# Folding the query and key projections of the second attention into one product made on the chip

**Profile.** How to read it: one execution, slowest core, us unless ns; L and a number is a source line. 1 busy time by engine, 2 the same in 40 slices (tenths; PEclk the granted TensorE clock), 3 DMA queues, 4 the chain that set the end, 5 groups by cost and what they waited for, 6 DMA issues and landing times.

```text
span 959.1 us, 17280 instructions
## 1 busy us (share of the span) xinstructions
PE 878.1 (92%) x4244; PEld 644.0 (67%) x4245; DVE 491.6 (51%) x1258; ACT 351.6 (37%) x746; POOL 341.5 (36%) x477
## 2 busy tenths in 40 slices
PE   4899999999999987878999679999999999999984
PEld 1456666666656555657888568788787877877763
DVE  2656666766666666684334333363347333543350
ACT  2433333333333325211223233463357334543441
POOL 1000000000000000016565625767566755665542
PEclk9999999999999998799999989999999999999998
DMA  9966666666556650511112355687669856785633
GB/s 347 369 230 251 256 247 258 253 247 226 219 219 230 229 220 22 187 45 45 60 50 66 104 213 97 123 235 175 109 145 266 224 108 109 202 195 108 106 58 45
DMA packets 42198, 165.44 MB, mean 172 GB/s; under 512 B 7872, under 2 KB 8128, under 8 KB 35392
## 3 DMA queue, kind: packets, MB, share of 16 engines
q1 hardware_dynamic: 23104, 125.26, 35.8%
q0 software_dynamic: 19072, 39.93, 22.1%
HBM read 131.98 MB, written 33.18 MB: 172 GB/s over the span
## 4 chain that ended last, share of the span: by engine, by line
PE 67%; DMA 12%; issue 7%; POOL 6%; DVE 4%; ACT 2%; DVEq 1%; ACTq 0%; POOLq 0%; SPq 0%
PE psQ L1437 10%; PE psR L1437 9%; PE psO L1437 8%; PE psS L1336 6%; PE psO L1343 6%; PE psA L1317 5%; PE psQ L1329 5%; POOL list_dram L570 5%; PE psO L1329 5%; PE psR L1329 5%; DMA list_dram<-entry_st,addr_st 4%; DMA out_dram<-acc,idxs 3%; PE psB L1317 2%; DMA ctxT_sb<-in_ctxT_dram 2%; PE psO L1411 2%
## 5 line engine op out<-in xcount | busy, mean ns | idle before, releaser
L1437 PE MATMUL psQ<-wts,xh 128*128 (+1 forms) x432 | 141.9, 410 | 15.6 <-issue 8.1
L519 POOL TENSOR_TENSOR rstd<-veps,minus_half 128x1 f32<-128x1 f32 x48 | 26.3, 549 | 352.8 <-DVE veps L895 352.8
L1437 PE MATMUL psR<-wts,xh 128*128 (+1 forms) x432 | 140.3, 406 | 3.4 <-DVE wts L1281 1.9
L1437 PE MATMUL psO<-wts,h_hi_T 128*128 (+1 forms) x432 | 133.7, 391 | 4.1 <-DVE h_lo_T L1009 4.1
L598 POOL DMA_INDIRECT out_dram<-acc,idxs x76 | 122.0, 1605 | 38.7 <-POOL idxg L591 21.4
L1009 DVE TENSOR_TENSOR h_lo_T<-psB,h_hi_T 128x256 fp32r<-128x256 f32 x108 | 45.7, 423 | 129.6 <-ACT h_hi_T L768 129.6
L1437 PEld LDWEIGHTS psQ<-wts,xh 128*128 128x128 f32 x432 | 79.3, 193 | 34.6 <-issue 19.5
L1437 PEld LDWEIGHTS psO<-wts,h_hi_T 128*128 128x128 f32 x432 | 81.2, 188 | 21.7 <-DVE h_lo_T L1009 3.2
L1437 PEld LDWEIGHTS psR<-wts,xh 128*128 128x128 f32 x432 | 78.3, 191 | 19.2 <-issue 5.4
L1437 PE MATMUL psQ<-wts,xl 128*128 (+1 forms) x216 | 86.0, 398 | 0.0
L1437 PE MATMUL psR<-wts,xl 128*128 (+1 forms) x216 | 85.5, 396 | 0.0
(11 more groups left out here) (196 smaller groups left out, 1472.5 us busy)
## 6 DMA issues: line engine op xcount, KB each, us to landing
ctxT_sb<-in_ctxT_dram SPq DMA_DIRECT2D x16, 2048.0 KB, 7.9
ctx_sb<-in_ctx_dram SPq DMA_DIRECT2D x16, 2048.0 KB, 7.7
raw<-in_ew_dram SPq DMA_DIRECT2D x16, 1536.0 KB, 6.7
acc<-in_x_dram SPq DMA_DIRECT2D x16, 256.0 KB, 8.0
mask_sb<-in_mask_dram SPq DMA_DIRECT2D x32, 128.0 KB, 3.0
xn_dram<-xn SPq DMA_DIRECT2D x16, 256.0 KB, 4.3
xT_dram<-xT SPq DMA_DIRECT2D x16, 256.0 KB, 3.0
xraw<-xT_dram SPq DMA_DIRECT2D x16, 256.0 KB, 2.7
```

Source lines behind the costliest of these rows:

```text
L1437: ins = pe.matmul(ps[:], a[:, c], w(c), start=first and k == 0, stop=last and k == 3 * chunks - 1)
```

**Old kernel.**

- time, median of 3 runs: 963.53 us (958.74 to 967.21)
- profiled execution: time, span: 960.78 us, 959.1 us
- TensorE (PE) matmul busy: 878.1 us, 92%
- VectorE (DVE) busy: 491.6 us, 51%
- ScalarE (ACT) busy: 351.6 us, 37%
- GpSimd (POOL) busy: 341.5 us, 36%
- moved by DMA: 165.44 MB, mean 172 GB/s

**Computes.**

```python
x = x + xattn(layernorm(x), ctx, ctx, mask)      # 32 sequences: 64 queries, 512 keys, width 512
x = x + attn(layernorm(x), Wq, bq, Wk, bk, Wv, bv)
x = x + moe(layernorm(x), router, e_bias, gate, up, down, shared gate/up/down)

def attn(x, ...):                                # the second attention, 64 x 64 per sequence, causal
    q = x @ Wq.T + bq;  k = x @ Wk.T + bk;  v = x @ Wv.T + bv
    s = where(causal, -inf, q @ k.T) / sqrt(512)
    return softmax(s) @ v

def route(x2d, ...):                             # 16 experts in 4 groups; 2 groups, then 4 experts kept
    scores = sigmoid(x2d @ router.T);  sc = scores + e_bias
    group_scores = sum(top_k(sc per group, 2))
    masked = where(expert's group is among the 2 best, sc, 0)
    tidx = top_k(masked, 4);  tw = scores[tidx] / (sum(scores[tidx]) + 1e-20) * 2.5
```

**Modification.** The scores of the second attention are (x Wq' + bq)(x Wk' + bk)'. They are now computed as (x M + b)x' plus one number per row and a constant, with M = Wq' Wk / sqrt(512) made on the chip at the start of the kernel, so that k is no longer projected or transposed. The routing ranks come from `max` and `max_index`, the routing weights are computed once for all tiles, the row sum of the first norm is taken on ScalarE, the mask is turned into a bias once and kept in DRAM, and the scaled, masked scores and their maximum come from one instruction.

```diff
 # --- start, TensorE: Wq and Wk are transposed on the chip, then multiplied
+def weight_transposes(loaded, n, banks, freed):
+    pe.wait_ge(loaded, 16)
+    for ec in range(DC):
+        ...
+        for c in range(DC):
+            last = pe.transpose(banks[ec][:, c * P:(c + 1) * P], w_raw[:, n, c, ec * P:(ec + 1) * P], ident[:])
+        last.then_inc(wT_done, 1)
+def qk_product(dc):
+    for ec in range(DC):
+        last = pe.matmul(qk_banks[dc][:], wq_rows[:, ec, dc * P:(dc + 1) * P], wk_rows[:, ec], start=(ec == 0), stop=(ec == DC - 1))
+    last.then_inc(qk_done, 1)
+def folded_bias(n, ps, cols, rows_of):
+    for ec in range(DC):
+        last = pe.matmul(ps[:], cols[:, ec], rows_of[:, ec], start=(ec == 0), stop=(ec == DC - 1))
+    last.then_inc(folded_done, 1)
 pe.wait_ge(ident_ready, 1)
+weight_transposes(wq_loaded, 0, wq_banks, False)
 pe.wait_ge(xn1_ready, 1)
 transposes(psB, xn1, DC, xT1_done)
+weight_transposes(wk_loaded, 1, wk_banks, True)
+pe.wait_ge(bias_loaded, 16)
+for n in range(2):
+    pe.wait_ge(wq_rows_ready, 2 + n)
+    transposes(bias_banks[n], bias_sb[:, n], DC, wT_done)
 ...
+qk_product(0)
+qk_product(1)
 pe.wait_ge(ctxT_loaded, 16)
 pe.wait_ge(xT1_ready, 1)
 scores(0, range(DC)).then_inc(S1_done, 1)
+qk_product(2)
+pe.wait_ge(bias_cols_ready, 1)
+qk_product(3)
+pe.wait_ge(bias_cols_ready, 2)
+folded_bias(0, psO2, bq_cols, wk_rows)
+pe.wait_ge(qk_lo_ready, 1)
+folded_bias(1, psS2, bk_cols, wq_rows)
+pe.wait_ge(qk_lo_ready, 2)
 pe_iter(0, True, False, False, True)
 # --- start, ScalarE and VectorE: copies to SBUF, and the split of the product in hi and lo
+act.copy(wq_rows[:, ec], wq_banks[ec][:]).then_inc(wq_rows_ready, 1)
+dve.tensor_copy(wk_rows[:, ec], wk_banks[ec][:]).then_inc(wk_rows_ready, 1)
+act.activation(w_hi[:, 0, dc], qk_banks[dc][:], ACT.Copy, scale=SCALE).then_inc(qk_hi_ready, 1)
+dve.scalar_tensor_tensor(out=w_lo[:, 0, dc], in0=qk_banks[dc][:], scalar=SCALE, in1=w_hi[:, 0, dc].bitcast(F32), op0=ALU.mult, op1=ALU.subtract)
 # --- start, SyncE: order of the loads
 load_x_tile(0)
-load_mask(0)
+sp.dma_start(mask_raw, mask).then_inc(mask_raw_loaded, 16)
+sp.dma_start(w_raw[:, 0], WT[0]...);  sp.dma_start(w_raw[:, 1], WT[1]...)
+sp.wait_ge(mask_rows_ready, 1)
+sp.dma_start(mask_dram, mask_rows).then_inc(mask_stored, 16)
+sp.dma_start(bias_sb[:]..., bqkv...).then_inc(bias_loaded, 16)
 load_ctxT(0)
-load_ctx(0)
 sp.wait_ge(x_loaded, 16)
 load_x_tile(1)
+sp.wait_ge(mask_stored, 16)
+load_mask(0)
+load_ctx(0)
 # --- every tile, TensorE (pe_iter)
 if B:
     pe.wait_ge(xT2h_ready, j + 1)
-    project(psQ, 2, j, v_done)
     project(psR, 0, j, q_done)
+    project(psQ, 1, j, v_done)
+if A:
+    pe.wait_ge(p1_ready, i + 1)
+    transposes(psA, prob1, KC, p1T_done)
 if C:
+    if B:
+        pe.wait_ge(xT2f_ready, j + 1)
     pe.wait_ge(xn3_ready, i - 1)
-    transposes(psA, xn3, DC, xT3_done)
+    transposes(xT3_bank(i), xn3, DC, xT3_done)
 if B:
     if not (type(j) is int and j == 0):
         pe.wait_ge(x2_ready, j)
-    project(psO2, 1, j, k_done)
-if A: ... transposes(psA, prob1, KC, p1T_done)
-if B: ... transposes(psB, qkv[:, 0], DC, qT_done)
+    pe.wait_ge(q_ready, j + 1)
+    transposes(psO2, qkv[:, 0], DC, qT_done)
+if A: ... pv(range(KC // 2))
 if C: ... logits
-if B: ... transposes(psA, qkv[:, 1], DC, kT_done)
-if A: ... pv(range(KC // 2))
 ...
-        last = pe.matmul(psS2[:, 0:P], qT[:, c], kT[:, c], start=(c == 0), stop=(c == DC - 1))
+        last = pe.matmul(psS2[:, 0:P], qT[:, c], xT2f[:, c], start=(c == 0), stop=(c == DC - 1))
 # --- every tile, ScalarE
+act.activation(sum_junk[:], acc[:, tile], ACT.Copy, accum_out=rowsum[0][:]).then_inc(sum1, 1)
-act.copy(kT[:]..., psA[:]).then_inc(kT_ready, 1)
+act.copy(xT2f[:].rearrange("p c n -> p (c n)"), psB[:]).then_inc(xT2f_ready, 1)
 # --- every tile, VectorE
-dve.tensor_reduce(out=rowsum[0][:], in_=row(j), axis=AX.X, op=ALU.add).then_inc(sum1, 1)
-dve.tensor_scalar(mask_bias[:], mask_sb[:], 0, NEG, ALU.is_equal, ALU.mult).then_inc(mask_bias_ready, 1)
-dve.scalar_tensor_tensor(out=s1[:], in0=psS[:], scalar=SCALE, in1=mask_bias[:], op0=ALU.mult, op1=ALU.add)
-dve.tensor_reduce(out=nmax1[:], in_=s1[:], axis=AX.X, op=ALU.max, negate=True)
+dve.tensor_tensor_reduce(out=s1[:], in0=psS[:], in1=mask_bias[:], scale=-SCALE, scalar=3e38, op0=ALU.add, op1=ALU.min, accum_out=nmax1[:])
-bias_step(1, psO2, k_done, k_ready)
+dve.tensor_tensor_reduce(out=xg_junk[:], in0=xn2[:], in1=bias_sb[:, 1], scale=1.0, scalar=0.0, op0=ALU.mult, op1=ALU.add, accum_out=row_bias[:])
-dve.scalar_tensor_tensor(out=s2[:], in0=psS2[:, 0:P], scalar=SCALE, in1=causal[:], op0=ALU.mult, op1=ALU.add)
+dve.scalar_tensor_tensor(out=s2[:], in0=psS2[:, 0:P], scalar=row_bias[:], in1=causal[:], op0=ALU.add, op1=ALU.add)
 # --- routing, VectorE: 16 steps a tile, were 24
-route_ranks(j): expert_above, expert_tied (128x256 comparisons), rank_all, sel_all
-route_weights(j): tw_raw, tw_den, tw_inv, tw_all
+step(dve.max(out=top[:], in_=masked[:]))
+step(dve.max_index(out=top_at[:], in_max=top[:], in_values=masked[:]))
+step(tt(picks, top_at[:, 0:K]..., iota_e[:]..., ALU.is_equal))
+step(dve.tensor_reduce(out=tile_row(sel_all, j), in_=picks.rearrange("p k e -> p e k"), axis=AX.X, op=ALU.add))
+def finals_weights():      # once for all tiles, in the shared experts' stage: five steps
+    ...
```

More of the change, by code:

```diff
@@ L104, in perceiver_block @@
         group_rank = sb("group_rank", [P, G])
-        group_in = sb("group_in", [P, G])
+        group_gap = sb("group_gap", [P, G, G])
+        iota_e = sb("iota_e", [P, E])
         masked = sb("masked", [P, E])
[L107 to L112, removed]
+        top = sb("top", [P, 8])
+        top_at = sb("top_at", [P, 8], mybir.dt.uint32)
+        tw_sum = sb("tw_sum", [P, NT])
+        tw_inv = sb("tw_inv", [P, NT])
         ident = sb("ident", [P, P])
@@ L156, in perceiver_block @@
         rinv2 = sb("rinv2", [P, 1], stack=phase1)
+        row_bias = sb("row_bias", [P, 1], stack=phase1)
+        bias_dot = sb("bias_dot", [P, 1], stack=phase1)
+        spare_col = sb("spare_col", [P, 1], stack=phase1)
+        bq_cols, bk_cols = qT, xT2f
+        mask_raw, mask_rows = mask_bias[0:B, :].bitcast(I32), xg_junk[0:B, 0:TK]
         psA = psum("psA")
@@ L168, in perceiver_block, with xT3_bank @@
         phase1.close()
+        wq_banks = [psQ, psR, psO2, psS2]
+        wk_banks = [psA, psO, psS, psQ]
+        bias_banks = [psR, psO2]
+        qk_banks = [psS2, psA, psQ, psR]
+        def xT3_bank(i):
+            return psA if type(i) is int and i == NT + 1 else psB
         y_rows = acc[:, 0:YR]
@@ L259, in perceiver_block @@
         ident_ready = sem("ident_ready")
-        w_hi_ready = sem("w_hi_ready")
-        w_lo_ready = sem("w_lo_ready")
-        mask_bias_ready = sem("mask_bias_ready")
+        mask_raw_loaded = sem("mask_raw_loaded")
+        mask_rows_ready = sem("mask_rows_ready")
+        mask_stored = sem("mask_stored")
+        wT_done = sem("wT_done")
+        wq_rows_ready = sem("wq_rows_ready")
+        wk_rows_ready = sem("wk_rows_ready")
+        bias_cols_ready = sem("bias_cols_ready")
+        qk_done = sem("qk_done")
+        qk_hi_ready = sem("qk_hi_ready")
+        qk_lo_ready = sem("qk_lo_ready")
+        folded_done = sem("folded_done")
+        folded_ready = sem("folded_ready")
+        bias_dot_ready = sem("bias_dot_ready")
+        v_hi_ready = sem("v_hi_ready")
+        v_lo_ready = sem("v_lo_ready")
+        xT2f_ready = sem("xT2f_ready")
+        row_bias_ready = sem("row_bias_ready")
         s1_ready = sem("s1_ready")
-        nmax1_ready = sem("nmax1_ready")
+        spare_written = sem("spare_written")
         v_ready = sem("v_ready")
         q_ready = sem("q_ready")
-        k_ready = sem("k_ready")
         x1_ready = sem("x1_ready")
@@ L371, in load_mask @@
                 for h in range(2):
-                    src = mask[bass.ds(2 * j + h, 1), :].to_broadcast([TQ, TK])
-                    sp.dma_start(mask_sb[h * TQ:(h + 1) * TQ, :], src).then_inc(mask_loaded, 16)
+                    src = mask_dram[bass.ds(2 * j + h, 1), :].to_broadcast([TQ, TK])
+                    sp.dma_start(mask_bias[h * TQ:(h + 1) * TQ, :], src).then_inc(mask_loaded, 16)
             def load_ctxT(j):
@@ L422, in sp_iter @@
                     sp.dma_start(xT3_dram[bass.ds(i - 2, 1)].rearrange("o p d -> p (o d)"), xT3[:].rearrange("p c n -> p (c n)")).then_inc(xT3_stored, 16)
-                if nxt2 and not first:
-                    sp.wait_ge(mask_bias_ready, i + 2)
-                    load_mask(i + 2)
+                if nxt and not first:
+                    sp.wait_ge(s1_ready, i + 1)
+                    load_mask(i + 1)
                 if nxt and not first:
@@ L683, in _, with square_step, sum_step @@
         def _(act):
-            def square_step(n, j):
+            def square_step(n, j, wait=True):
                 mean, sq = ((mean1, sq1), (mean2, sq2), (mean3, sq3))[n]
-                act.wait_ge(mean, j + 1)
```

(169 more changed lines are left out.)

163 lines of the change are left out of this document (84 added, 79 removed).

**Forecast.** The prediction took TensorE to bound the first stage: 963.5 - 54.7 (removed work) + 3 (new waits) + 20 (start) = 932 us, less 2 for shorter routing chains, so 930 us, 8 times in 10 between 912 and 948.

**Outcome.** Change in run time: -3.1%.

| | before | after |
|---|---|---|
| time, median | 961.13 us (957.68 to 967.21, 4 runs) | 933.54 us (930.73 to 935.41, 4 runs) |
| profiled execution: time, span | 960.78 us, 959.1 us | 935.41 us, 933.7 us |
| ratio of the runs, 95% interval | | 0.9693 [0.9662, 0.9724] |

A forecast was written before the change was run, and what follows sets the result against it.

The forecast's parts named there:

- The removed work: First stage, TensorE's queue: one split projection (2.86 us) and four transposes of k (0.56 us) leave, 3.42 us a tile, 54.7 us.
- small new waits: First stage: fewer products between the transposes of the probabilities and their use, so 3 us taken off the saving.
- The price of the start: Before the first projection: new transposes and fp32 products on TensorE and later first scores leave 20 us.
- The added work: Start of the kernel, TensorE: 24 products at 0.96 us and transposes, 28.6 us, of which 9 us fall into idle time.
- VectorE was not the limit, so none of this enters the sum: First stage: VectorE, busy 68.49 of 100 us, loses several steps and gains one dot product per row; counted as nothing.
- The shorter routing chains: End of the first stage: shorter chains of routing steps may give back 2 us more.
- The five new steps of the weights: End of routing, in the shared experts' stage: five small steps added while the last tiles lose some; counted as zero.

**Why the time fell by 3.1%, and what of the forecast held.**

**The main cause.** One of three split projections and the four transposes of k left TensorE's queue in the first stage, where TensorE was busy for 100.00 of 100 us. The period of a tile fell from 21.78 to 18.80 us, 46.5 us over the 15 periods between the first and the last tile's projections, and products at the start took 21.2 us of it back. With twelve unread matmuls a tile put back into the changed kernel the period was 21.53 us and the time 974.1 us instead of 933.5: what is in TensorE's queue there is in the time. The short period also needs VectorE to keep up: with the old routing of 24 VectorE steps a tile in the changed kernel it was 20.13 us and the time 951.0.

**The removed work, forecast 3.42 us a tile and 54.7 us.** The mechanism held, the size was too large: 46.5 us came in the 15 periods, where 15 x 3.42 is 51.3. For the last tile nothing more came: the stretch behind its projections became 2.8 us shorter, but with everything of the change except the fold it did so too (37.20 us there, 37.43 in the changed kernel). The steady period fell by 2.98 us. The missing 0.44 us a tile is in short groups of TensorE that took longer in the new order. Before the change, in TensorE's timeline:

```profile
63.29 0.96 PE L1372 MATMUL psS<-rw_sb,xT 128*128 128x16 f32 x8
64.10 0.63 PE L1317 MATMUL psA<-ident,qkv 128*128 128x128 f32 x4
...
66.53 0.66 PE L1317 MATMUL psB<-ident,xn 128*128 128x128 f32 x4
67.02 1.06 PE L1396 MATMUL psS<-kT,qT 128*128 128x128 f32 x8
```

The router's product took 0.81 us of the queue and the transposes of the first norm 0.49; after the change they took 0.91 (135.17 to 136.08) and 0.61 (136.08 to 136.69). Three more short groups grew by 0.07 to 0.10 each. The forecast took off 3 us for small new waits, since fewer products now stand between the transposes of the probabilities and their use. The steady loss is nearer to 15 x 0.44 = 6.6 us, and it was no such wait: with the unread projection as filler all but one of these groups were as long as without it. What makes them longer is not shown. Their order alone does not: with the same order and a wait of 0.79 us of TensorE just ahead, in the run with ten of the old routing steps moved later, the transposes of the first norm took 0.49 us again (160.34 to 160.83).

**The price of the start, forecast 20 us.** Measured 21.2, and partly by luck, as two errors worked against each other. The added work was 27.1 us of the queue instead of 28.6: the products took 0.86 to 0.88 us each (30.87 to 34.31 for four), less than the 0.96 taken from one that stood alone, and the transposes 6.3 us instead of 5.6. Of it 9 us were to fall into idle time, but before the first projection TensorE's waits came to 15.1 us before the change and 11.3 after it, 3.7 less; the first scores took 1.8 us less of the queue besides (3.6 instead of 5.3). From 9.12 us to the first transposes of the probabilities at 41.17 TensorE stood still for only 0.5 us. With all 24 products issued twice, the first projection came 21.0 us later and the time was 22.5 us longer, so the start is TensorE's own.

**"VectorE was not the limit, so none of this enters the sum": this step failed,** though no figure of the sum shows it, because the change did lighten VectorE. The forecast read VectorE's 68.49 us of 100 before the change as room and did not ask what stands ahead of the steps that TensorE needs, in a period that is 3 us shorter. It held for the old period: with everything of the change but the fold, VectorE was down to 49.80 us of 100 and the kernel no faster (964.0 us, ratio 1.0033 [1.0004, 1.0062]). It did not hold for the new one: with the fold and the old 24-step routing the period was 20.13 us and the time 951.0 us, since VectorE reached the masked scores of the second attention too late and TensorE stood still for 1.27 us a tile. With ten of those steps moved to later places it was 20.67 us and 960.3 us, ratio 0.9966 [0.9934, 0.9999], so nearly all that the fold brings was gone. In the changed kernel VectorE arrives there 0.49 us early. So the fold brings the time, and in the orders of work tried it needs the short routing. Whether the old routing could be placed without loss, with its 14 steps on the groups of experts behind the first norm too, as before the change, was not tried, nor whether the fold also needs the lighter mask, scores and row sum, which both runs kept. The whole change without the short routing was worth 0.3 to 1.2% (in two placings), the whole change without the fold nothing, and the two together 3.1%.

The Trainium skill says in "Perfetto Trace Analysis", section "Identifying the Most-Contended Engine", that for VectorE the occupancy is a fair measure of how close it is to its roofline. Here that was no warning of when it would hold another engine up: in the run with the old routing it was busy for 66.14 of 100 us, 13.3 us a tile and so less than the 18.80 us period, and TensorE waited for it all the same. The Trainium skill also says in "TensorE: Matmul & The Clock Gate", section "Architectural detail: the array is 16× 32×32, not 1× 128×128", that VectorE's queue is strictly first in, first out. The trace agrees: in that run the scores were ready at 140.05 us and were taken at 141.94, behind ranks and weights that TensorE did not wait for.

**The tail and the last stages.** The shorter routing chains were to give back 2 us at the end of the first stage; the stretch from the last tile's projection to the prefix sums was 40.19 us, became 37.43, and was 37.20 with everything of the change except the fold, so this belongs to the other parts, of which the forecast named the shorter routing, and not to the fold. The five new steps of the weights were counted as zero. The stages behind took 563.5 us after, against 560.9 before, but also 563.8 with the fold and the old routing, which does not have these steps, and 566.1 with everything but the fold. Runs of one kernel lie up to 10 us apart, and this difference is left open.

In sum, a fall of 33.5 us from 963.5 was forecast and one of 27.6 from 961.1 measured, 25.4 in the two profiled executions. In these the removed work gave 46.5 us, 5.2 less than its term with the deduction; the tail gave 2.8 instead of 2; the start cost 1.2 more; and the last stages took 2.6 more. The false assumption on VectorE did not show in the time only because another part of the change, which the sum set to zero, made VectorE fast enough. That was luck.

**What to carry to other kernels.**

Where one engine's queue is full, count what leaves it; but before the saving is booked, look in every other engine's queue for work that the full engine does not wait for, standing ahead of a step that it does need. Take such a step's slack from the timeline (here 0.49 us of VectorE's idle time and about 0.5 of TensorE's own lead), and hold it against how much the period shrinks. The share of busy time does not show it: 13.3 us of VectorE's work a tile looked like room in 18.80. A change to the second engine that measures nothing on its own may be what the first one needs: try the two together before either is dropped.

**What the runs showed of the hardware.**

- Sorting by instructions made for it is short on small rows: `MAX8` over 128x16 took 0.17 us, the search of the eight places 0.08 + 0.17 us, and the two steps on 128x64 that make the selection of it 0.23 and 0.26, where five comparisons and sums of 128x256 took 0.42 us each, one behind the other at about 0.46 us. VectorE of the kernel after:

```profile
135.38 0.17 DVE L1054 MAX8 top<-masked 128x8 f32<-128x16 f32 x1
...
136.19 0.08 DVE L1059 MATCH_VALUE_LOAD top_at<-top,masked 128x8 f32 x1
136.25 0.17 DVE L1059 FIND_INDEX8 top_at<-top,masked 128x8 uint32<-128x16 f32 x1
```

- The masked scores and their maximum over 128x512 came out of one instruction of 0.69 us and a read of 0.08, before the change out of two of 0.68 and 0.69.
- At the end of the first stage TensorE waited 0.35 us for the transposed probabilities, 1.63 for the second norm and 0.68 for its copy. Its granted clock was 1.00 up to 330 us, 0.73 on average from 330 to 332 and 0.50 from 332 to 336, the lower of its two levels (1.2 instead of 2.4 GHz), with four matmuls of 512 columns in 1.87 us of the queue (332.75 to 334.62) instead of 1.03. From 338 us it was 1.00 again. Before the change the same waits stood there, and the granted clock from 356 to 363 us was 0.51.
